# Earlier loads, later stores, diagonals built one tile ahead, and a bounded gather of expert weights in a state-space and mixture-of-experts kernel

### What does this kernel compute?

```python
xn = _layernorm(x, axis=-1)
s  = selective_state_space(xn)     # in_proj 1024 -> 2048, depthwise conv of 4 taps, silu,
                                   # scan h = dA*h + (delta*x)*B over 4096 steps, 16 states
                                   # for each of 1024 channels, y = sum_n h*C + D*x,
                                   # then out_proj of concat(y, z), 2048 -> 1024
g  = silu(mixture(xn))             # 8 experts 1024 -> 512 -> 1024, each token goes to 2 of them,
                                   # plus one shared expert for every token
out = x + s * g
```

### What does the change do?

The weight row indices of a routed piece get 8192 added where the piece two before it, which used the same buffer, has the same expert; the gather has a bound of 1151, and rows beyond it aren't transferred. The first piece moves from step 8 to step 9, and the loads that the first piece needs (`sp_shared`) are issued by SyncE at step 8, the activations ahead of the weights. Stores of a piece's result are issued one piece later. In the output tiles, the load of the next tile stands ahead of the store of the last one, the gather of expert results ahead of the residual addition, and VectorE builds the diagonals of a tile ahead of the previous tile's product, in a gap before the tile. In the early steps the loads of `x` stand ahead of the stores of the transposed rows. The casts of some expert weights move by a step, and in the prologue two weight loads on GpSimd wait for the statistics of token tiles 3 and 5.

```diff
@@ -25,10 +25,10 @@
 PAIRS_AT = {0: [5], 2: [6, 7], 3: [8], 4: [9, 10], 5: [11, 12], 6: [13], 7: [14, 15]}
 WIN = ((0, 2), (2, 4), (4, 8), (8, 12), (12, 16))
 PRO_PAIRS = 5
-PIECE_FROM, PIECE_TO = 8, 42
+PIECE_FROM, PIECE_TO = 9, 42
 TILE_FROM = 43
-CAST_AT = {1: [0], 2: [1], 3: [2], 4: [3], 5: [4], 6: [5], 7: [6], 8: [7, 8], 9: [9], 10: [10], 11: [11],
-           12: [12], 13: [13, 14], 14: [15], 15: [16, 17], 20: [18], 24: [19]}
+CAST_AT = {1: [0], 2: [1], 3: [2], 4: [3], 5: [4], 6: [5], 7: [6], 8: [7], 9: [8], 10: [9, 10], 11: [11],
+           12: [12, 13], 13: [14], 14: [15], 15: [16], 16: [17], 20: [18], 24: [19]}
 
 
 class Counts:
@@ -240,10 +240,7 @@
         def psb(name):
             return ps[name][:, :].bitcast(BF16)
 
-        rest = spread(NPC - 1, PIECE_FROM + 1, PIECE_TO)
-        pieces = {PIECE_FROM: ([0], [])}
-        for k in rest:
-            pieces[k] = tuple([j + 1 for j in half] for half in rest[k])
+        pieces = spread(NPC, PIECE_FROM, PIECE_TO)
         tiles = spread(17, TILE_FROM, NS - 8)
         late = spread(NT - 4 - 17, NS - 8, NS - 2)
         for k in late:
@@ -448,25 +445,26 @@
                          in_=sb["zr"][:, h * 2 * T:(h + 1) * 2 * T].rearrange(
                              "p (k t) -> p k t", k=2)).then_inc(*up16("zst%d" % h, cc, j))
 
+        def sp_shared(sp):
+            sp.wait_ge(*at_nrm(NT - 1))
+            sp.wait_ge(*at("ip", 0, 15))
+            sp.wait_ge(*at("wics3"))
+            sp.wait_ge(*at("xtw"))
+            sp.wait_ge(*at("xts0", NP - 2))
+            sp.wait_ge(*at("xts1", NP - 1))
+            sp.wait_ge(*at("gl", NT - 1))
+            sp.wait_ge(*at("b1d"))
+            sp_xT(sp, 0)
+            for nm, src in (("w1", "w1_d"), ("w2", "w2_d")):
+                sp.wait_ge(*at("cw_" + nm, 8))
+                sp.dma_start(out=sb[nm + "a"][:, :], in_=ap[src][1024:1152, :]
+                             ).then_inc(*up16(nm + "sh"))
+
         def sp_piece(sp, j):
-            if j == 0:
-                sp.wait_ge(*at_nrm(NT - 1))
-                sp.wait_ge(*at("ip", 0, 15))
-                sp.wait_ge(*at("wics3"))
-                sp.wait_ge(*at("xtw"))
-                sp.wait_ge(*at("xts0", NP - 2))
-                sp.wait_ge(*at("xts1", NP - 1))
-                sp.wait_ge(*at("gl", NT - 1))
-                sp.wait_ge(*at("b1d"))
-                for nm, src in (("w1", "w1_d"), ("w2", "w2_d")):
-                    sp.wait_ge(*at("cw_" + nm, 8))
-                    sp.dma_start(out=sb[nm + "a"][:, :], in_=ap[src][1024:1152, :]
-                                 ).then_inc(*up16(nm + "sh"))
-                sp_xT(sp, 0)
             if j + 1 < NSH:
                 sp_xT(sp, j + 1)
-            if j >= 1:
-                sp_yo(sp, j - 1)
+            if j >= 2:
+                sp_yo(sp, j - 2)
 
         def sp_xT(sp, j):
             if j >= 2:
@@ -536,8 +534,8 @@
 
         def program_sp(sp):
             sp_x(sp, 0)
+            sp.dma_start(out=sb["idb"][:, :], in_=ap["c_id"]).then_inc(*up16("k_idb"))
             sp_x(sp, 1)
-            sp.dma_start(out=sb["idb"][:, :], in_=ap["c_id"]).then_inc(*up16("k_idb"))
             sp_x(sp, 2)
             sp_x(sp, 3)
             for nm, src in (("tap", "w_tap"), ("aneg", "c_alog"), ("dv", "w_dv"), ("dtb", "c_dtb"),
@@ -590,22 +588,25 @@
                     sp_window(sp, c + 2)
                 if s >= 1:
                     sp_y(sp, s - 1)
+                if s == PIECE_FROM - 1:
+                    sp_shared(sp)
                 if s == TILE_FROM - 1:
+                    sp_yo(sp, NPC - 2)
                     sp_yo(sp, NPC - 1)
                     sp_out_begin(sp)
                     sp_tile_load(sp, 0)
                 for j in piece_items(s, 0):
                     sp_piece(sp, j)
                 for t in tile_items(s, 0):
+                    if t + 1 < NT - 3:
+                        sp_tile_load(sp, t + 1)
                     if t >= 1:
                         sp_tile_store(sp, t - 1)
-                    if t + 1 < NT - 3:
-                        sp_tile_load(sp, t + 1)
-                for i in pairs_of(s):
-                    sp_xtt(sp, i)
                 for i in pairs_of(s + 1):
                     for t in (2 * i, 2 * i + 1):
                         sp_x(sp, t)
+                for i in pairs_of(s):
+                    sp_xtt(sp, i)
                 if g >= 4 and c + 1 < NCH:
                     sp_z(sp, c + 1, g)
                 b = batch_at(s - 1)
@@ -622,9 +623,9 @@
                 for j in piece_items(s, 1):
                     sp_piece(sp, j)
                 for t in tile_items(s, 1):
-                    sp_tile_store(sp, t - 1)
                     if t + 1 < NT - 3:
                         sp_tile_load(sp, t + 1)
+                    sp_tile_store(sp, t - 1)
                 for t in early_tiles(s):
                     if t == NT - 4:
                         sp_tile_store(sp, t - 1)
@@ -1223,7 +1224,6 @@
         def act_tile(act, t):
             if t == 0:
                 act_zs(act, 0)
-            act_zs(act, t + 1)
             act.wait_ge(*at("og", t))
             if 1 <= t < 18:
                 act.wait_ge(*at("om", t - 1))
@@ -1237,6 +1237,7 @@
             for h in range(2):
                 op = act.activation(dst[:, h * 512:(h + 1) * 512], ps[X[h]][:, :], AF.Silu)
             op.then_inc(*up("sg", t))
+            act_zs(act, t + 1)
 
         def act_filler_a(act, s):
             for i in pairs_of(s):
@@ -1490,6 +1491,12 @@
             dve.tensor_scalar(sb["tq"][:, 0:NB], sb["tq"][:, 0:NB], 7.0, 128.0, ALU.min, ALU.mult
                               ).then_inc(*up("tab", 12))
             dve.wait_ge(*at("tab", 12))
+            dve.tensor_tensor(sb["tc1"][:, 2:NB], sb["tq"][:, 2:NB], sb["tq"][:, 0:NB - 2], ALU.is_equal
+                              ).then_inc(*up("tab", 13))
+            dve.wait_ge(*at("tab", 13))
+            dve.scalar_tensor_tensor(sb["tq"][:, 2:NB], sb["tc1"][:, 2:NB], 8192.0, sb["tq"][:, 2:NB],
+                                     ALU.mult, ALU.add).then_inc(*up("tab", 14))
+            dve.wait_ge(*at("tab", 14))
             dve.tensor_scalar(sb["ixw"][:, :], sb["tq"][:, 0:NB], sb["ctab"][:, CT_P:CT_P + 1], None,
                               ALU.add).then_inc(*up("ixw"))
 
@@ -1660,7 +1667,6 @@
 
         def dve_tile(dve, t):
             p = t % 2
-            dve_dg(dve, t + 1)
             dve.wait_ge(*at("sg", t))
             dve.wait_ge(*at("os", t))
             if t >= NT - 4:
@@ -1689,6 +1695,11 @@
                 for t in early_tiles(s - 1):
                     if t != NT - 4:
                         dve_tile(dve, t)
+            for t in tile_items(s, 1):
+                dve_dg(dve, t)
+            for t in early_tiles(s):
+                if t % 2 == 0:
+                    dve_dg(dve, t)
             if batch_at(s) is not None:
                 dve_route_a(dve, batch_at(s))
             for i in pairs_of(s):
@@ -1707,10 +1718,16 @@
                 dve_table_a(dve)
             if s == TILE_FROM - 1:
                 dve_dg(dve, 0)
+            for t in early_tiles(s):
+                if t % 2 == 1:
+                    dve_dg(dve, t)
             for t in tile_items(s - 1, 1):
                 dve_tile(dve, t)
 
         def dve_gap4(dve, s):
+            for t in tile_items(s + 1, 0):
+                if t >= 1:
+                    dve_dg(dve, t)
             for t in tile_items(s, 0):
                 dve_tile(dve, t)
             for t in early_tiles(s):
@@ -1843,6 +1860,12 @@
                 out=out, out_offset=None, in_=src,
                 in_offset=bass.IndirectOffsetOnAxis(ap=idx, axis=0))
 
+        def gather_new(gp, out, src, idx):
+            return gp.indirect_dma_start(
+                out=out, out_offset=None, in_=src,
+                in_offset=bass.IndirectOffsetOnAxis(ap=idx, axis=0),
+                bounds_check=gp_last[0], oob_is_err=False)
+
         def gp_x(gp, j):
             if j >= NPC or j < NSH:
                 return
@@ -1874,7 +1897,7 @@
                 gp.wait_ge(*at("b1d"))
             else:
                 gp.wait_ge(*at("gel", j - 2))
-            gather(gp, w1(j)[:, :], ap["w1_d"], sb["ixw"][:, q:q + 1]
+            gather_new(gp, w1(j)[:, :], ap["w1_d"], sb["ixw"][:, q:q + 1]
                    ).then_inc(*up16("w1g%d" % (q % 2), j))
 
         def gp_w2(gp, j):
@@ -1883,7 +1906,7 @@
             q = j - NSH
             if q >= 1:
                 gp.wait_ge(*at("w2m", j - 2, 1))
-            gather(gp, w2(j)[:, :], ap["w2_d"], sb["ixw"][:, q:q + 1]
+            gather_new(gp, w2(j)[:, :], ap["w2_d"], sb["ixw"][:, q:q + 1]
                    ).then_inc(*up16("w2g%d" % (q % 2), j))
 
         def gp_piece(gp, j):
@@ -1924,16 +1947,21 @@
                          in_=ap["x"][t * 128:(t + 1) * 128, :],
                          accum_op=ALU.add).then_inc(*up16("xac%d" % p, t))
 
+        gp_last = []
+
         def program_gp(gp):
```

(11 more changed lines are left out.)

### Where does the old version spend its time?

One profiled execution on the slowest core, in us unless ns is written; L12 is line 12 of the kernel. 1 busy time (PEld: TensorE's weight loads), 2 busy tenths in 40 slices (PEclk: granted clock), 3 DMA queues, 4 the chain that ended last, 5 costly groups with the idle time before them and its releaser, 6 DMA issues.

```text
span 2595.5 us, 27185 instructions; the slowest of 8 cores (2513.1 to 2595.5 us)
## 1 busy us (share of the span) xinstructions
PE 1575.4 (61%) x8005; PEld 769.1 (30%) x8005; DVE 1972.6 (76%) x1283; ACT 1565.2 (60%) x2442; POOL 927.0 (36%) x357
## 2 busy tenths in 40 slices
PE   2543242220778686677877878576666767565656
PEld 1321121110334343333444444232222223221222
DVE  4168596691898799598889888778788897976676
ACT  1444252330888589697998899675655475635452
POOL 1018042161000236455567466513323324232432
PEclk8766675655889898888898989887787888877777
DMA  9659798988357835878658665944555445543443
GB/s 161 122 171 108 100 141 86 181 163 133 94 111 154 218 125 163 220 232 220 238 186 256 218 217 173 213 167 139 134 158 145 111 107 147 150 103 81 114 105 89
DMA packets 211952, 399.27 MB, mean 154 GB/s; under 512 B 78584, under 2 KB 135416, under 8 KB 197570
## 3 DMA queue, kind: packets, MB, share of 16 engines
q1 hardware_dynamic: 174946, 217.25, 33.0%
q0 software_dynamic: 36864, 180.30, 30.9%
HBM read 331.98 MB, written 116.22 MB: 173 GB/s over the span
## 4 chain that ended last, share of the span: by engine, by line
DMA 25%; DVE 19%; issue 18%; ACT 16%; PE 11%; POOL 4%; another core or an unknown queue 3%; SPq 3%; DVEq 0%; ACTq 0%; POOLq 0%
PE P L353 11%; DVE W L1580 10%; DMA xf<-x 5%; ACT dA L1154 5%; DMA yzt<-yz_d 4%; DMA xo<-x 3%; DVE W L1607 3%; DMA w2a<-w_d,ixw 3%; DMA w2b<-w_d,ixw 2%; DMA xw<-xnt_d 2%; POOL xg L1842 2%; ACT L1154 2%; POOL xs_d L1835 1%; DMA xs_d<-xn,ixs 1%
## 5 line engine op out<-in xcount | busy, mean ns | idle before, releaser
L1580 DVE TENSOR_TENSOR_SCAN W<-dA,W 128x2055 bf16<-128x2055 f32 x256 | 1133.2, 4434 | 125.4 <-ACT dA L1154 110.0
L1154 ACT ACTIVATE dA<-delta,aneg 128x512 f32<-128x512 f32 x1024 | 653.7, 711 | 215.9 <-DVE W L1580 211.8
L353 PE MATMUL P<-W,idb 128*128 128x512 bf16 x1024 | 279.8, 434 | 145.7 <-DVE W L1624 145.7
L1624 DVE TENSOR_TENSOR W<-W,Cb 128x8192 bf16<-128x8192 bf16 x64 | 283.2, 4426 | 7.8 <-DVE hcar L1617 2.0
L1607 DVE TENSOR_TENSOR W<-u,Bb 128x8192 bf16<-128x8192 bf16 x64 | 282.7, 4418 | 5.7 <-DMA Bb<-bc_d 5.7
L353 PE MATMUL P<-xw,wic 128*128 128x512 bf16 (+1 forms) x960 | 226.5, 392 | 75.7 <-DMA xw<-xnt_d 35.6
L1835 POOL DMA_INDIRECT xs_d<-xn,ixs x64 | 168.1, 2627 | 269.9 <-DVE base L1442 254.0
L1842 POOL DMA_INDIRECT xg<-xs_d,ixx x78 | 252.5, 3237 | 21.1 <-issue 20.2
L1842 POOL DMA_INDIRECT y<-y_d,ixy x64 | 247.9, 3874 | 17.3 <-issue 17.3
L353 PE MATMUL P<-wo,yzt 128*128 128x512 bf16 x960 | 240.2, 414 | 11.1 <-ACT yzt L1219 7.0
L353 PE MATMUL P<-w2a,hT 128*128 128x512 bf16 x560 | 156.3, 430 | 110.3 <-DMA w2a<-w_d,ixw 64.9
(11 more groups left out here) (177 smaller groups left out, 2130.5 us busy)
## 6 DMA issues: line engine op xcount, KB each, us to landing
wic<-wic_d SPq DMA_DIRECT2D x112, 384.0 KB
y_d<-yo SPq DMA_DIRECT2D x55, 512.0 KB
w_d<-w_w POOLq DMA_DIRECT2D x18, 1024.0 KB, 27.1
xf<-x SPq DMA_DIRECT2D x32, 512.0 KB
Bb<-bc_d SPq DMA_DIRECT2D x8, 2048.0 KB
Cb<-bc_d SPq DMA_DIRECT2D x8, 2048.0 KB, 14.2
yzt<-yz_d SPq DMA_DIRECT2D x28, 512.0 KB, 6.2
xo<-x POOLq DMA_DIRECT2D x28, 512.0 KB
```

Of the source, the lines that this page charges most:

```text
L353: return pe.matmul(out, lhsT, rhs, start=first, stop=last, skip_group_check=True)
L1154: op = act.activation(apv(sb["dA"], ((k % 3) * 4 + m) * WS + 1, [[1, T]]), sb["delta"][:, (s % 2) * T:(s % 2 + 1) * T], AF.Exp, scale=sb[" ...
L1580: dve.tensor_tensor_scan(w, apv(sb["dA"], (k % 3) * 4 * WS, [[1, 4 * WS - 1]]), w, 0.0, ALU.mult, ALU.add).then_inc(*up("sc", k))
L1624: dve.tensor_tensor(w, w, apv(sb["Cb"], 0, [[T, NST], [1, T]]), ALU.mult).then_inc(*up("hc", s))
```

### What were the times without the change?

| what | value |
|---|---|
| median of 2 executions | 2593.0 us (2575.34 to 2610.66) |
| profiled execution: its time, and the span of its slowest core | 2597.07 us, 2595.5 us |
| spans of the eight cores | 2513.1 to 2595.5 us, granted TensorE clock 0.794 to 0.802 |
| VectorE busy | 1972.6 us (76%) |
| TensorE busy | 1575.4 us (61%) |
| ScalarE busy | 1565.2 us (60%) |
| the 256 scans (line 1580) | 1133.2 us busy, 4434 ns each |
| HBM read, written | 331.98 MB, 116.22 MB |

### What did the forecast say?

VectorE was taken to set the pace, so only its idle time could go: 55 us early, 80 expert pieces, 40 output tiles, prologue zero, sum 175, taken as 165. Forecast 2428 us, range 2370 to 2510.

### Did it help?

Change in run time: -9.9%.

The changed kernel takes 2335.36 us (2330.78 to 2339.95) where the one before takes 2593.0; the ratio is 0.9006, 95% interval 0.8732 to 0.9281. Run again, with four executions of it and seven of the kernel before, it takes 2306.66 us against 2558.47, ratio 0.9036, interval 0.8963 to 0.911.

What follows compares the result with a forecast made beforehand.

Steps and rivals of the forecast that it cites:

- VectorE sets the pace: Whole kernel: VectorE is busy 1972.6 of 2595.5 us, so gain can come only from its roughly 620 us idle.
- 55 us for the early steps: Early steps, 240 to 780 us: earlier x loads and first-piece loads return 55 of 127 us of VectorE waits.
- 80 us for the expert stage: Expert pieces, 780 to 1880 us: skipping over half the gather traffic cuts TensorE's and VectorE's waits, for 80 us.
- the term for the output tiles: Output tiles: diagonals and loads made ahead break the TensorE, VectorE, ScalarE round trip, for 40 of 79 us.
- The prologue: Prologue: earlier x loads against later weight loads, counted as zero.
- The 10 us that the prediction took off: Whole sum: 175 us cut to 165, as the slowest core may be another one and tighter.

Runs made afterwards that it cites:

- the early part alone: Kernel before with x loads ahead of stores, first piece and casts a step later with loads ahead, piece stores one piece later: 2477.3 us against 2547.04, ratio 0.975.

### Why the direction was right and the size was not

The main cause of the measured gain is the output tiles. From step 44 to the end the eight cores' median fell from 779 to 645 us, 134 of the 238 us by which the medians of all stages fell, and the kernel before with the tile moves alone takes 2415.7 us instead of 2548.62 (ratio 0.947). The larger part of that is one swap on SyncE: with only the next tile's load put ahead of the last tile's store, the stretch takes 699 us.

The prediction said that VectorE sets the pace, that the change leaves its work alone, and that the gain is idle time. That holds: its busy time is 1972.6 and 1969.9 us, and its idle time falls by some 250.

It forecast 55 us for the early steps, less than half of the 127 us of waits that it had counted, because the DMA engines were 87 to 90% busy and the bytes stay. That size was about right: with the early part alone, steps 3 to 11 took 56 to 63 us less than in kernels of the same chip without it, and the whole kernel 70 us less (2477.3 against 2547.04). VectorE's wait for loads of x fell from 63.7 to 9.1 us and the one wait at the first expert piece from 63.1 to 25.1, with a new one of 12.9 for the window of C. So more of the waits went than the forecast had; that the busy DMA engines held back the rest wasn't tested.

It forecast 80 us for the expert stage, and that term was too large. The stage gained some 35 by the cores' median: the bounded gather is worth 24 to 29 of it (the whole change without the bound took 1040 us there, with it 1011 and 1016), and the later pieces and stores nothing that shows. The prediction had over half of the gathers' traffic go, and it did: 46 of the 78 weight gathers of routed pieces move no rows, and TensorE's waits for these gathers fell from 113 to 47 us. But it took most of VectorE's 147.9 us of waits for ScalarE's in_proj evacuation (the copy of the projection's results out of TensorE's accumulators) for a consequence of them. From step 12 to 43 VectorE waits 136.4 us for that before and still 82.2 after, on core 1. What holds the evacuation there was not isolated; TensorE's wait for ScalarE's copies of expert results is longer than before (55.9 us before, 86.4 after, 79.1 in the changed kernel without the bound).

The step that failed is the term for the output tiles: 40 us of 79, where 134 came. It failed twice. First, the 79 us were two rows of VectorE's waits, while its idle time in that stretch was 172 us (784 us long, 612 busy); the sum was taken from the rows picked, not from the stretch. A third row of the same kind, the same product waiting for the other gate buffer, was left out:

```profile
DVE xo L1682 <- ACT gs L1238: 31.1, 4, 9.6
```

Second, the cause was read from the longest wait on TensorE, 87 us for diagonals (the scaled identities by which TensorE adds the gathered expert results). Building the diagonals ahead alone changed nothing that shows in the time (ratio 0.998), and TensorE then waited for other steps of the same loop. That loop ran over SyncE: its store of a tile waits for the residual's transfer, which waits for the tile's product, and the load of rows for a later tile was issued behind that store; ScalarE takes the SiLU of these rows ahead of the next gate, and the next product needs the gate. ScalarE stood 245.7 us for those rows, and the chain of waits named the pair, the residual's transfer (6.44 us in one turn) and the load behind it (6.04 us), 15 times; the two kinds of transfer together held 192 of its 784 us in that stretch. The prediction mentioned it in half a sentence and gave it no price of its own. That the sum came as near as it did is partly luck: the expert term, some 45 us too large, hid half of the 94 us that this one lacked.

The three moves that pay were measured one behind the other. The load ahead of the store gave 78 to 80 us; behind it the diagonals gave 22, which alone had given 8 to 10, and behind those the gather of expert results ahead of the residual addition 32, down to 645 us. That gather was not moved alone. ScalarE's SiLU of the next tile's rows, which the change also puts behind the gate, gave nothing on top; it too could open the loop, and what it would bring by itself was not run.

The prologue was counted as zero. It wasn't isolated: to step 3 kernels with the new prologue take 253 to 264 us, kernels with the old one 252 to 267. The 10 us that the prediction took off, as the slowest core might be another one and tighter, went the wrong way: the slowest core lay 41 us above the cores' median before (2595.5 and 2554.5 us) and 20 after (2338.4 and 2318.4).

The Trainium skill's page Perfetto Trace Analysis, section Optimization Strategy, says to look for the gaps of the most-contended engine within a stretch, and from there for what it waits on and what will release it. This trace agrees: VectorE's gaps from step 44 on, 172 us, followed back lead through ScalarE to the load behind SyncE's store, while the longest wait of TensorE named the diagonals, and building them ahead alone took 2542.43 us against 2547.04.

### What carries over to other kernels?

An engine that issues loads and stores in order turns a store's wait into a wait for the next load: put the load first wherever its buffer is already free, and look on every issuing engine for the same order. The bottleneck engine's idle time in a stage (length less busy time) is the ceiling of what the stage can give, and not yet its price: here VectorE idled 157, 165 and 172 us in the three stages on core 1, and got 80, 53 and 136 back. Ask which waits fill it, and follow the chain around until it closes; a long wait on another engine may be one whose end alone frees nothing. A move that brings next to nothing alone can be worth 22 us behind another one, so test a group of reorderings together as well as one by one.

### What did the runs show of the hardware?

Rows that the bound leaves out of a gather (those whose index was raised beyond 1151) are still packets. The packets are 211952 with and without it; those under 512 B rose from 78584 to 84472, by 5888, which is 46 gathers (23 pieces, two matrices) of 128 rows, while 48.26 MB went. The median from issue to landing of the gathers into one of the buffers, of which some still move their rows, fell only from 10.5 to 7.4 us, without and with the bound, core 1:

```profile
w2a<-w_d,ixw POOLq DMA_INDIRECT x19, 10.5
```

```profile
w2a<-w_d,ixw POOLq DMA_INDIRECT x19, 7.4
```

SyncE's wait for the residual's transfer is still 208.8 us in the tile stage of the changed kernel, where it had been 334.4. It costs little there, since the next tile's load is issued ahead of it: VectorE's idle time in that stage is 36 us.
